# Attention with experts: token transposes placed among the values products, gate products by batch, order by two products, experts one group of heads later, expert rows loaded ahead of layouts

### What is the reference?

```python
def _L0_attn_ref(x, Q, K, VO):
    xq = jnp.einsum('btd,hrd->bthr', x, Q)
    xk = jnp.einsum('bud,hrd->buhr', x, K)
    scores = jnp.einsum('bthr,buhr->bthu', xq, xk) / sqrt(dim)
    attn = jax.nn.softmax(scores, axis=3)
    return jnp.einsum('bthu,bud,hde->bte', attn, x, VO)

def _L0_ffn_ref(x, wg, w1, b1, w2, b2):
    tokens = x.reshape(-1, d_model)
    T = tokens.shape[0]
    capacity = int(CAPACITY_FACTOR * T / num_experts)
    gates = jax.nn.softmax(tokens @ wg)
    expert_idx = jnp.argmax(gates, axis=-1)
    mask1 = jax.nn.one_hot(expert_idx, gates.shape[-1], dtype=gates.dtype)
    pos = jnp.sum(jnp.cumsum(mask1, axis=0) * mask1, axis=-1).astype(jnp.int32) - 1
    keep = (pos < capacity).astype(gates.dtype)
    ...
    dispatched = jnp.einsum('sec,sm->ecm', dispatch, tokens)
    h = jax.nn.relu(jnp.einsum('ecm,emf->ecf', dispatched, w1) + b1[:, None, :])
    expert_out = jnp.einsum('ecf,efm->ecm', h, w2) + b2[:, None, :]
    combined = jnp.einsum('sec,ecm->sm', combine, expert_out)
    return combined.reshape(x.shape)

x = L0_attn_x                      # (4, 512, 128), 16 heads of rank 64, 8 experts, DFF 512
xn = _layernorm(x, axis=-1)
x = x + _L0_attn_ref(xn, ...) + _L0_ffn_ref(xn, ...)
```

### Which lines change?

TensorE transposes the tokens of a batch between the ninth and tenth of a step's twelve values products, and their split is the first work of ScalarE and VectorE in the next step. The gate products, one block of 32 before, are four blocks of eight in four steps, in another PSUM bank. The order of tokens took 16 products; now GpSimd sums the one-hot counts of the tiles before in four doubling additions, and TensorE makes two products. Statistics, normalisation, row numbers and scatter come later by one to four steps, the low token rows of batches 2 and 3 in group 4. The experts stand behind group 4 instead of 3. There SyncE issues the layouts of the last step behind the first expert loads and the first expert's store (`expert_io(0, ...)` and `expert_io(1, ...)`), not ahead of them.

```diff
-    EXPERTS_AT = 4
+    EXPERTS_AT = 5
...
-        onehot = sb("onehot", [P, TILES, E], bf16)
+
+        PADS = TILES // 2
+        counts = [sb(f"counts{i}", [P, PADS + TILES, E], bf16) for i in range(3)]
+        onehot = counts[0][:, PADS:PADS + TILES, :]
...
+        TOKENS_IN = {(1, 1): 1, (1, 2): 2, (1, 3): 3}
+        TOKENS_BEHIND = {(1, 2): 1, (1, 3): 2, (2, 0): 3}
+        LOGITS_IN = {(1, 0): 0, (1, 2): 1, (1, 3): 2, (2, 0): 3}
+        PLACES_IN = (2, 2)
...
-            for part in steps(sp, one):
+            def one_but_last(quad, k, batch):
+                if not (isinstance(quad, int) and (quad, k) == (EXPERTS_AT - 1, 3)):
+                    one(quad, k, batch)
+
+            for part in steps(sp, one_but_last):
...
-                elif part == (EXPERTS_AT - 1, 2):
+                elif part == (EXPERTS_AT - 1, 1):
                     sp.wait_ge(scattered, 16 * TILES)
                     for q in range(2):
                         load_rows(q, q)
                     load_w1(1)
                 elif part == "experts":
+
                     expert_io(0, 0, behind=False)
                     expert_io(1, 1)
+                    one(EXPERTS_AT - 1, 3, None)
                     with sp.Fori(1, E // 2 - 1) as i:
                         for q in range(2):
                             expert_io(i * 2 + q, q)
...
                     take_first(1)
-                    inverse_root(1, NT, TILES)
                     load_vo(2)
                 elif part == (0, 2):
+                    take_first(2)
+                    load_vo(3)
+                elif part == (0, 3):
+                    inverse_root(1, NT, TILES)
+                    take_first(3)
+                elif part == (1, 0):
                     pool.wait_ge(scale_ok, 1)
                     normalise(1)
-                    take_first(2)
-                elif part == (0, 3):
+                elif part == (1, 1):
                     normalise(2)
-                    load_vo(3)
-                elif part == (1, 0):
+                elif part == (1, 2):
                     normalise(3)
-                    take_first(3)
-                elif part == (1, 1):
+                elif part == (1, 3):
                     clear_rows(0)
-                elif part == (1, 2):
                     clear_rows(1)
+                elif part == (2, 0):
+                    clear_rows(2)
+                    clear_rows(3)
                     low_tokens(1)
-                elif part == (1, 3):
-                    clear_rows(2)
-                    low_tokens(2)
-                elif part == (2, 0):
-                    clear_rows(3)
-                    low_tokens(3)
+                elif part == (2, 1):
+
                     pool.wait_ge(onehot_ok, 1)
+                    for i, back in enumerate((1, 2, 4, 8)):
+                        src, to = counts[0 if i == 0 else 2 - i % 2], counts[1 + i % 2]
+                        ins = pool.tensor_tensor(to[:, PADS:PADS + TILES, :], src[:, PADS:PADS + TILES, :],
+                                                 src[:, PADS - back:PADS + TILES - back, :], ALU.add)
+                        if back < 8:
+                            link(ins)
+                        else:
+                            ins.then_inc(counts_ok, 1)
                     link(pool.tensor_tensor(r3[:, 2, :, :], onehot[:, :, :], first_slot[:, :].unsqueeze(1).to_broadcast([P, TILES, E]), ALU.mult))
                     fold(r1[:, 5, :], r3[:, 2, :, :])
                     pool.wait_ge(gate_exp_ok, 1)
                     fold(r1[:, 2, :], r3[:, 1, :, :], gate_sum_ok)
-                elif part == (2, 1):
+                elif part == (2, 2):
...
-                elif part == (2, 2):
+                elif part == (2, 3):
                     pool.wait_ge(zero_ok, 64)
                     pool.wait_ge(idx_ok, 3)
                     scatter(0, 3)
-                elif part == (2, 3):
+                elif part == (3, 0):
                     scatter(3, 6)
-                elif part == (3, 0):
-                    scatter(6, 10)
                 elif part == (3, 1):
-                    scatter(10, 13)
+                    scatter(6, 9)
                 elif part == (3, 2):
-                    scatter(13, 16)
+                    scatter(9, 12)
+                elif part == (3, 3):
+                    scatter(12, 16)
+                elif part == (4, 0):
+                    low_tokens(2)
+                elif part == (4, 1):
+                    low_tokens(3)
...
-                elif (quad, k) == (1, 0):
-                    high_tokens(1)
-                elif (quad, k) == (1, 1):
-                    high_tokens(2)
-                elif (quad, k) == (1, 2):
-                    high_tokens(3)
                 elif (quad, k) == (1, 3):
                     high_rows(1)
-                elif (quad, k) == (2, 0):
+                elif (quad, k) == (3, 2):
                     high_rows(2)
-                elif (quad, k) == (2, 1):
+                elif (quad, k) == (3, 3):
                     high_rows(3)
...
+            def ahead(quad, k):
+
+                if isinstance(quad, int) and (quad, k) in TOKENS_BEHIND:
+                    high_tokens(TOKENS_BEHIND[quad, k])
...
-                if part == (1, 3):
+                if part == (2, 1):
...
+            def ahead_of_maxima(quad, k):
+                if (quad, k) in TOKENS_BEHIND:
+                    low_tokens(TOKENS_BEHIND[quad, k])
+
             def behind_first_maxima(quad, k):
                 if (quad, k) == (0, 0):
                     w_low(3)
-                elif (quad, k) == (1, 0):
-                    low_tokens(1)
-                elif (quad, k) == (1, 1):
-                    low_tokens(2)
-                elif (quad, k) == (1, 2):
-                    low_tokens(3)
-                elif (quad, k) == (1, 3):
-                    dve.wait_ge(logits_made, 1)
-                    dve.wait_ge(const_ok, 7)
-                    parts = XT[1][:, 0:TILES * 2 * E].rearrange("p (t s e) -> p t s e", s=2, e=E)
-                    link(dve.tensor_copy(logits[:, :, :], parts[:, :, 0, :]))
-                    dve.tensor_tensor(logits[:, :, :], logits[:, :, :], parts[:, :, 1, :], ALU.add).then_inc(logits_read, 1)
                 elif (quad, k) == (2, 1):
-                    dve.wait_ge(place_made, 1)
-                    dve.tensor_copy(logits[:, :, :], XT[1][:, 0:TILES * E].rearrange("p (t e) -> p t e", e=E)).then_inc(place_read, 1)
-                    dve.wait_ge(gate_sum_ok, 1)
-                    dve.reciprocal(r1[:, 3, :], r1[:, 2, :]).then_inc(gate_sum_ok, 1)
+                    dve.wait_ge(logits_read, B)
+                    link(dve.tensor_reduce(r1[:, 0, :], logits[:, :, :], AX.X, ALU.max))
+                    dve.tensor_tensor(r3[:, 0, :, :], logits[:, :, :], over_e(r1[:, 0, :]), ALU.subtract).then_inc(gate_in_ok, 1)
 
             def behind_third_maxima(quad, k):
                 if (quad, k) == (0, 0):
                     statistics(1)
-                elif (quad, k) == (0, 1):
+                elif (quad, k) == (0, 2):
+                    statistics(2)
+                elif (quad, k) == (0, 3):
                     link(statistics(3))
-                elif (quad, k) == (0, 2):
+                elif (quad, k) == (1, 0):
                     scale_rest()
-                elif (quad, k) == (1, 3):
-                    dve.wait_ge(logits_read, 1)
-                    link(dve.tensor_reduce(r1[:, 0, :], logits[:, :, :], AX.X, ALU.max))
-                    dve.tensor_tensor(r3[:, 0, :, :], logits[:, :, :], over_e(r1[:, 0, :]), ALU.subtract).then_inc(gate_in_ok, 1)
-                elif (quad, k) == (2, 0):
+                elif (quad, k) == (2, 1):
+                    link(dve.tensor_tensor(r3[:, 2, :, :], logits[:, :, :], over_e(r1[:, 0, :]), ALU.is_equal))
+                    link(dve.tensor_tensor(r3[:, 2, :, :], r3[:, 2, :, :], order[:, :].unsqueeze(1).to_broadcast([P, TILES, E]), ALU.mult))
+
+            def ahead_of_last_low_part(quad, k):
+                if (quad, k) == (0, 1):
+                    dve.wait_ge(wg_hi_ok, 1)
+                    dve.tensor_tensor(wg_r[:, 1, :], wg_sb[:, :], wg_r[:, 0, :].bitcast(fp32), ALU.subtract).then_inc(wg_ok, 1)
+                elif (quad, k) == (0, 3):
+                    moments(NT, TILES)
+                    scale_first(NT, TILES)
+                elif (quad, k) in LOGITS_IN:
+                    b = LOGITS_IN[quad, k]
+                    own = logits[:, b * NT:b * NT + NT, :]
+                    dve.wait_ge(logits_made, b + 1)
+                    parts = M[0][:, 0:NT * 2 * E].rearrange("p (t s e) -> p t s e", s=2, e=E)
+                    link(dve.tensor_copy(own, parts[:, :, 0, :]))
+                    dve.tensor_tensor(own, own, parts[:, :, 1, :], ALU.add).then_inc(logits_read, 1)
+                elif (quad, k) == (2, 1):
+                    dve.wait_ge(const_ok, 7)
```

(98 more changed lines are left out.)

### Where does the old version spend its time?

One profiled execution on the slowest core, in us unless ns is written; L12 is line 12 of the kernel. 1 busy time (PEld: TensorE's weight loads), 2 busy tenths in 40 slices (PEclk: granted clock), 3 DMA queues, 4 the chain that ended last, 5 costly groups with the idle time before them and its releaser, 6 DMA issues.

```text
span 560.0 us, 10315 instructions
## 1 busy us (share of the span) xinstructions
PE 534.2 (95%) x2779; PEld 441.3 (79%) x2779; DVE 451.7 (81%) x774; ACT 411.8 (74%) x734; POOL 236.9 (42%) x199
## 2 busy tenths in 40 slices
PE   4789999999879999999999999999999999999997
PEld 4467787788669988888888888888888888888876
DVE  5998969788735558888888888888888888888884
ACT  4668758788712138888888888888888888888884
POOL 6359824778612217722222277422222522222221
PEclk9999999999979999999999999999999999999999
DMA  5888754667454525555455555545455555555510
GB/s 150 150 152 148 137 139 118 154 183 192 138 158 135 140 56 154 149 124 123 122 122 122 128 152 131 133 117 135 120 126 120 122 123 127 131 131 131 133 56 20
DMA packets 58037, 72.85 MB, mean 130 GB/s; under 512 B 8752, under 2 KB 31568, under 8 KB 58000
## 3 DMA queue, kind: packets, MB, share of 16 engines
q1 hardware_dynamic: 55952, 66.90, 47.7%
q0 software_dynamic: 2048, 5.51, 5.7%
HBM read 11.29 MB, written 4.72 MB: 29 GB/s over the span
## 4 chain that ended last, share of the span: by engine, by line
PE 79%; DVE 7%; issue 5%; ACT 4%; SPq 1%; DMA 1%; POOL 1%; DVEq 0%; ACTq 0%; POOLq 0%
PE SC L1242 9%; PE SC L1243 9%; PE OUT L1270 9%; PE OUT L1272 9%; PE M L1164 9%; PE OUT L1271 9%; PE OUT L1306 9%; DVE negmax L913 3%; PE OUT L1201 2%; PE M L1399 2%; PE OUT L1399 2%; PE OUT L1202 2%; PE OUT L1203 2%; ACT p_hi L779 1%; DVE p_lo L1025 1%
## 5 line engine op out<-in xcount | busy, mean ns | idle before, releaser
L581 POOL TENSOR_TENSOR acc<-acc,y_sb 128x512 f32<-128x512 f32 x62 | 125.4, 2023 | 239.2 <-ACT y_sb L767 233.2
L913 DVE TENSOR_REDUCE negmax<-M 128x1 fp32r<-128x512 f32 x256 | 169.8, 685 | 33.6 <-PE M L1164 30.8
L1025 DVE TENSOR_TENSOR p_lo<-probs,p_hi 128x1024 fp32r<-128x1024 f32 x128 | 167.5, 1309 | 25.9 <-ACT p_hi L779 25.9
L774 ACT ACTIVATE probs<-SC 128x1024 f32<-128x1024 f32 x128 | 132.9, 1038 | 68.2 <-PE SC L1243 68.1
L779 ACT ACTIVATE p_hi<-SC 128x1024 fp32r<-128x1024 f32 x128 | 133.5, 1043 | 0.0
L1242 PE MATMUL SC<-q_hh,k_hl 128*128 128x512 f32 x256 | 101.3, 396 | 3.8 <-DVE xp L896 2.3
L1164 PE MATMUL M<-k_hl,q_hh 128*128 128x512 f32 x256 | 97.3, 420 | 3.1 <-DVE negmax L913 1.7
L1243 PE MATMUL SC<-q_ml,k_1h 128*128 128x512 f32 x256 | 100.1, 391 | 0.0
L1270 PE MATMUL OUT<-p_hi,xa 128*128 128x512 f32 x252 | 99.8, 396 | 0.0
L1272 PE MATMUL OUT<-p_lo,xa 128*128 128x512 f32 x252 | 99.8, 396 | 0.0
L1271 PE MATMUL OUT<-p_hi,xa 128*128 128x512 f32 x252 | 99.5, 395 | 0.0
(11 more groups left out here) (189 smaller groups left out, 587.4 us busy)
## 6 DMA issues: line engine op xcount, KB each, us to landing
q_hh<-hi_made SPq DMA_DIRECT2D x124, 128.0 KB, 2.4
q_ml<-lo_made SPq DMA_DIRECT2D x62, 128.0 KB, 2.4
k_hl<-hi_made SPq DMA_DIRECT2D x62, 128.0 KB, 2.4
k_hl<-lo_made SPq DMA_DIRECT2D x62, 128.0 KB, 2.4
k_1h<-hi_made SPq DMA_DIRECT2D x62, 128.0 KB, 2.4
w_cur<-W SPq DMA_DIRECT2D x58, 128.0 KB, 2.0
w_cur<-in_L_ffn_w SPq DMA_DIRECT2D x16, 256.0 KB, 2.9
expert_rows_in<-eo POOLq DMA_DIRECT2D x4, 320.0 KB, 3.0
```

The costliest lines, as they stand in the source:

```text
L581: pool.tensor_tensor(acc[:, b, :, :], acc[:, b, :, :], y_sb[s2.par][:, :, :], ALU.add).then_inc(acc_ok, 1)
L774: act.activation(probs[half][:, :], SC[half][:, :], ACT.Exp, scale=SCALE)
L913: dve.tensor_reduce(negmax[s.par][:, j % 2, j // 2 * 32:j // 2 * 32 + 1], M[j % 2][:, :], AX.X, ALU.max, negate=True).then_inc(max_ok, 1)
L1025: dve.tensor_tensor(lo, probs[half][:, :], hi.bitcast(fp32), ALU.subtract).then_inc(p_lo_ok, 1)
```

### How long did it take before?

| | us |
|---|---|
| median of 3 executions | 562.5 (560.63 to 564.78) |
| profiled execution, own time | 561.79 |
| its span | 560.0 |
| PE busy | 534.2 (95%) |
| DVE busy | 451.7 (81%) |
| ACT busy | 411.8 (74%) |
| POOL busy | 236.9 (42%) |

### Did it help?

The edit hardly moved the run time (+0.44%).

| | before | changed |
|---|---|---|
| median of 20 executions, us | 562.27 (559.63 to 566.22) | 564.81 (562.46 to 568.42) |
| profiled execution, own time, us | 561.79 | 562.46 |
| its span, us | 560.0 | 560.6 |
| ratio | | 1.0044, 95% interval 1.0023 to 1.0065 |

The changed kernel is 2.5 us slower. Its profiled execution is the fastest of its twenty, so the two traces, with spans of 560.0 and 560.6 us, hold only 0.6 us of this difference.

The account below looks back on a forecast made before the run. TensorE was taken as busy nearly throughout, leaving token and gate steps and the experts' entry open. Early gain 3.5 us, expert loss 1 us: 562.5 - 3.5 + 1 = 560.0 us, 8 times in 10 within 555.5 to 564.0.

Parts of the forecast that it names:

- the sum for the early steps: Steps where token and gate work sits between heads: four savings less about 1 us back, 3.5 us gained.
- The early gain: Token and gate work between heads, rearranged so that TensorE waits less and keeps its clock: 3.5 us gained.
- fuller VectorE step: Logits chain falling into one step of VectorE, and the counts onto GpSimd: about 1 us back.
- token parts: Early steps: the second score product's wait for the low token parts goes, 1.6 us.
- clock: Early steps: gate products by batch keep long products around them, avoiding the fallen clock behind one block: about 1.4 us.
- order products: Early steps: two products for the order of tokens instead of sixteen, about 0.5 us.
- statistics: Early steps: statistics taken later, about 1 us gained.
- The wait for expert rows: Expert stage: expert 2's 3.6 us wait moves to expert 4, with a lower-clock product; stage may lose 1 to 2 us.
- The weights of expert 1: Experts' entry: they still start with the split of expert 0's weights, so expert 1's products hardly begin sooner.
- The other side as forecast: Strongest way to a slower result: low clock behind expert gaps, and crowded VectorE eating the early gain: 564.5 us.
- the gaps among the experts: Expert stage: gaps at expert 1's weights and expert 4's rows end in a low clock, 3 to 4 us more.
- crowded VectorE step: Early steps, in the slower case: the VectorE step that takes the logits chain eats the early gain.

### Why was the prediction wrong?

The main cause of the measured outcome is an early DMA load. GpSimd loads the third quarter of VO (the combined value and output weights, a quarter for four heads) 3.8 us earlier than before, ahead of layouts that SyncE issues and TensorE waits for, and this took back what the token and gate work had gained. With the third and fourth quarter loaded later, and the subtractions that wait for them, the changed kernel took 559.92 us instead of 564.81 (ratios to the kernel before 0.9962 and 1.0044). A second DMA order costs time in both kernels and is not what separates them: with only the last layouts moved behind the expert stage's last load, the changed kernel took 556.10 us (0.9895). Either one alone turns the change into a gain.

- **Forecast: 560.0 us, within 555.5 to 564.0; measured: 564.81.** The forecast was a gain of 2.5 us and it became a loss of 2.5 us, outside the range. The step that failed is the sum for the early steps, a gain of 3.5 us, which left out the VO loads: it put them at nothing. In the traces they cost 3.1 us at one step, and 4.6 us in the ratios.
- **The early gain (said: 3.5 us, of which about 1 us was already taken off for a fuller VectorE step).** The sum came, and more. The four steps with most of this work fell from 38.7 to 33.4 us, TensorE was busy for all of 70 to 100 us at a granted clock of 1.00, and no wait for low token parts was left. The two steps behind them, where VectorE now works out the order of tokens, took 1.1 us more, as said. From the first shift products to the end of group 3 the kernel with the VO loads later takes 128.8 us (17.18 to 146.00) against 133.7 before, a gain of 4.9 us. The single terms (token parts, clock, order products, statistics) were not timed apart.
- **What was left out.** In the kernel before, a pow of 3.3 us on GpSimd stood ahead of the load of the third VO quarter, and so the load was issued at 38.6 us, behind the first key layouts of heads 4 and 5 (37.2 us). The change moves the pow away, and the load starts at 34.8 us, ahead of them. The layouts of the keys that the row maxima read, 128 KB each and issued 1.2 us earlier than before, land after 6.7 to 7.2 us instead of 2.4 to 3.9, and TensorE stands for 2.9 us at head 4's maxima. I read the moved pow as work taken off a busy stretch and never asked what it had held back. The swap of these two lines alone in the kernel before brought the slow landings (6.4 to 6.6 us), a wait of 2.1 us and a ratio of 1.0027 (1.0003 to 1.0051). Of the 4.6 us between the two changed kernels the traces show these 3.1; where the rest lies is not shown. A lower clock may have a part in it: in one profile with the loads early the stall was followed by a granted clock of 0.66 for 5 us, and the step took 11.7 us instead of the 10.4 of the changed kernel's own profile and the 7.3 of before.
- **The wait for expert rows (said: it moves from expert 2 to expert 4, with the slow product behind it; stage the same or 1 to 2 us longer).** The mechanism was right and the size too small: a wait of 4.9 us where there had been 3.6, a second product (24 second-layer products of an expert) of 4.94 us where there had been 4.66, and a stage 2.6 us longer where the sum had 1. The forecast had the rows there 23.5 to 25.5 us into the stage, and TensorE took them up at 24.7. But its own terms, a store at 12.5 to 14.5 us, 6.3 us of issues and 3 us to land, add up to 21.8 to 23.8. The store came at 12.8 us and the rows 11.9 us behind it, not 9.3. So expert 4's rows were taken up at 24.7 us, where the kernel before had them at 24.5, and whatever the early rows had gained until then was gone. Behind them the three transposes and the second product took 2.3 us more than in the kernel before at that place, nearly all of the 2.6.
- **The weights of expert 1 (said: its products hardly begin sooner).** Right: the first one began 6.46 us into the stage, and 6.55 in the kernel before. TensorE now stands idle for 2.4 us ahead of it, which is not a cost against the kernel before, since there it waited for rows and ran at a lower clock in the same time. The load is issued when GpSimd has split expert 0's weights (179.26 us); ScalarE's part of the split of expert 1's weights starts at 182.00, GpSimd's part ends at 183.97, and the product starts at 184.07.
- **That the ten issues are the cause of the wait for rows** is shown by placing. Ahead of all expert loads: 5.4 us wait at expert 2, stage 54.9 us. Behind the first store (the change): 4.9 us at expert 4, 54.8 us. Behind the loop, but ahead of the last second weights: 3.9 us at these, 53.9 us. Behind those too: 0.9 us at these, 48.4 us. The change moved the wait; it did not take it away. With the layouts ahead of all expert loads, as in the kernel before, the changed kernel took 565.08 us, so their new place did not make it slower either.
- **The other side as forecast (564.5 us)** named the gaps among the experts and a crowded VectorE step that eats the early gain. The time was almost that, but by luck: the gaps were there and cost 2.6 us, the crowded step cost only the 1.1 us already in the sum, and the early loss came from the DMA engines. It is luck as well that the kernel with the VO loads later came within 0.1 us of the 560.0 forecast: its early part gained 4.9 us and not 3.5, and its stage took 55.6 us, 3.4 more than before and not 1.

GpSimd's and SyncE's transfers are on different queues and still delay each other here: landings of 2.4 us become about 7 when a VO quarter is loaded beside them. The page "DMA: Bandwidth & Descriptors" of the Trainium skill says in its section on queues, rings and completion order that each DMA engine goes round between the queue rows that have work, a packet at a time. The trace agrees in that SyncE's layouts took longer beside GpSimd's loads; the order of single packets is not shown.

That the clock falls after a gap and comes back is seen in this trace by 4.94 us behind a wait of 4.88 us and 3.07 us for the same 24 products otherwise. The granted clock was 0.50 from 202 to 206 us, the lower level, and 1.00 again from 208 us. The page "TensorE: Matmul & The Clock Gate" of the Trainium skill says in its first part that the engine's default is the lower of 1.2 and 2.4 GHz and that activity releases it. The trace agrees.

What stays open: the traces hold 0.6 us of the 2.5 us between the two kernels, and of the gains of the two better placings 1.5 and 2 us are in no trace. No run moved the load of expert 1's weights, and the move of the experts behind group 4 was not timed by itself. No run put the VO loads later and the layouts behind the last weights at once, and none put the layouts of the kernel before there, so how much of that gain needs the change is not known.

### What carries over to other kernels?

An instruction that is moved away from ahead of a DMA issue starts that DMA earlier: before moving it, look which transfers on other queues are in flight then and who waits for them. Where one queue serves two kinds of consumers, a block of issues costs its length wherever it stands ahead of a load with a near deadline; list the deadlines of all loads behind it, to the very last one, before choosing its place. And after removing a wait, ask which input is the next to be missing, since the engine gets there sooner.

### What did the runs show of the hardware?

The load of one VO quarter's first rows, one 512-byte row for each of four heads repeated to 128 partitions (256 KB), landed 8.3 to 8.8 us after its issue in the changed kernel. The 256 KB load with a separate source for each partition, issued 0.8 us ahead of it on the same queue, took 4.2 to 4.5 us. So the second landed about 4.5 us behind the first, and these numbers do not show that the repeated rows cost anything. The DMA engines were busy for 0.93 of the time from 40 to 50 us while only 180 GB/s moved.

The cost of a gap on TensorE can be larger than the gap: after 4.4 to 5.4 us of waiting for rows the next 24 second-layer products took 4.9 to 5.2 us instead of 3.07, about 2 us more, in each of the three runs that had such a wait. The length of one wait does not set it alone. In the kernel before with one VO load earlier, waits of 1.9 and 1.7 us ended 4.5 us apart, and the 24 products behind the second took 5.68 us, with a granted clock of 0.50 from 164 to 172 us. In the run of 556.10 us the first 24 such products behind a single wait of 2.6 us took 3.07.
